# Vector work reordered in one unit of four of two attention layers, and code tiles re-timed in the last layer, of a four-layer kernel on one core

## The diff under test

In VectorE's list of both attentions, for the units with i = 2 only (0, 1, 2, 3 counted), two pieces go behind the low part of `oT`: in `b_` the third code point (two additions), and in `d_` the low part of q. In the other units nothing is moved. In the last block the due times change: signed tiles from 36.0 to 39.6 (points 3.3 apart and not 3.0), shared units from 5.5 to 4.7. No operation, wait or buffer is added or removed.

```diff
@@ grouped_attention, vector, steps
                     yield after(c, 7.95)
-                    code_points(st.sums if signed else None, dve, c, 2)
+                    if i != 2:
+                        code_points(st.sums if signed else None, dve, c, 2)
                     yield after(c, 8.0)
...
-                    if q_jobs(c) and rope:
+                    if q_jobs(c) and rope and i < 2:
                         yield after(c, 8.2)
                         q_low(q_before(c), qT[nhalf], roped[:, rots % 2], i)
                     yield after(c, 9.5)
                     if valid(c, 1):
                         dve.wait_ge(act_o, c)
                         low(oT[:, 1], ps_v[:], oT[:, 0], v_bias(c)).then_inc(dve_o, 1)
+                    if q_jobs(c) and rope and i == 2:
+                        q_low(q_before(c), qT[nhalf], roped[:, rots % 2], i)
+                    if i == 2:
+                        code_points(st.sums if signed else None, dve, c, 2)
@@ swiglu
-        TILE = 12 * 3.0
+        TILE = 12 * 3.3
         FIRST = 9.0
-        UNIT = 5.5
+        UNIT = 4.7
```

## The program it belongs to

```python
# layers 1 and 3 (layer 3 with rotary embedding and a causal mask, layer 1 with biases)
q, k, v = x_normed @ Wq, ctx @ Wk, ctx @ Wv
x = x + softmax(q k^T * scale) v @ Wo
# layer 3, feed-forward
absmax = max(|w|) per block of 64;  idx = searchsorted(bounds, w / absmax)
dq = NF4_CODE[idx] * absmax                  # for w1, w2, w3 (35 tiles of 128 x 512 in all)
x = x + (silu(x_normed @ dq1.T) * (x_normed @ dq2.T)) @ dq3.T
```

## Where the time went without the edit

| | |
|---|---|
| median of 3 runs | 1899.9 us (1897.43 to 1900.27) |
| the profiled execution's own time | 1905.6 us |
| its span, first to last instruction | 1903.6 us |
| mean granted TensorE clock | 0.963 of full speed |
| busy share of the span | PE 92%, DVE 77%, ACT 56%, POOL 57% |
| layer 1's attention (`b_`) | from about 191 to 841 us |
| layer 3's attention (`d_`) | from about 1053 to 1690 us |
| last block (`e_`) | from about 1691 us to the end |

### Its profile

The page is one execution under the profiler, slowest core; times in us unless marked ns, Lnnn a source line. Parts: engine busy times, 40 slices in busy tenths (PEclk is TensorE's granted clock), DMA queues, the critical chain, the costliest instruction groups (busy, mean ns, idle before and its releaser), DMA issues.

```text
span 1903.6 us, 26246 instructions
## 1 busy us (share of the span) xinstructions
PE 1749.8 (92%) x8645; PEld 1433.9 (75%) x8645; DVE 1461.5 (77%) x2540; ACT 1067.3 (56%) x2555; POOL 1077.0 (57%) x960
## 2 busy tenths in 40 slices
PE   6878899999999999988789899999999999989899
PEld 4656678888788888776556678888888888778777
DVE  6975699999999995578756788888888888868620
ACT  5335677787777876551453455554655555546520
POOL 7657375555655556355303476676866768536600
PEclk8888999999999999999879899999999999999999
DMA  3002112211122111130001111111111111012111
GB/s 133 1 25 77 45 45 62 67 45 50 45 62 66 46 50 39 33 92 3 23 23 56 36 37 45 50 34 39 45 45 40 39 34 40 24 50 67 57 40 39
DMA packets 54135, 88.07 MB, mean 46 GB/s; under 512 B 9008, under 2 KB 15792, under 8 KB 53744
## 3 DMA queue, kind: packets, MB, share of 16 engines
q1 hardware_dynamic: 54000, 86.39, 15.0%
HBM read 75.62 MB, written 10.75 MB: 45 GB/s over the span
## 4 chain that ended last, share of the span: by engine, by line
DVE 23%; PE 22%; issue 17%; POOLq 16%; POOL 10%; ACT 6%; DVEq 5%; DMA 1%; SPq 0%; ACTq 0%
POOLq L284 10%; DVE b_st_u L211 7%; POOLq L282 6%; PE c_ps L66 5%; PE e_ps L66 5%; DVEq L212 3%; POOL d_roped L1108 3%; PE b_ps_o L66 3%; PE b_ps_job L66 2%; ACT b_st_sign L192 2%; PE a_ps L66 1%; PE d_ps_job L66 1%; POOL d_pt_sign L281 1%; POOL d_wo L1113 1%; POOL d_wq L1113 1%
## 5 line engine op out<-in xcount | busy, mean ns | idle before, releaser
L66 PE MATMUL b_ps_o<-b_wo,b_oT 128*128 128x512 f32 x768 | 191.0, 398 | 20.3 <-DVE b_oT L1355 20.3
L66 PE MATMUL d_ps_o<-d_wo,d_oT 128*128 128x512 f32 x768 | 194.5, 402 | 12.1 <-DVE d_oT L1354 12.0
L281 POOL TENSOR_SCALAR b_pt_sign<-b_pt_sign 128x512 f32<-128x512 f32 x112 | 80.9, 722 | 204.1 <-ACT b_pt_sign L273 193.9
L66 PE MATMUL d_ps_job<-xnT,d_wq 128*128 128x512 f32 x768 | 193.9, 405 | 1.7 <-DVE d_rot_b L1364 1.6
L66 PE MATMUL b_ps_job<-xnT,b_wq 128*128 128x512 f32 x768 | 189.0, 398 | 6.3 <-DVE b_qT L1355 6.1
L66 PEld LDWEIGHTS b_ps_o<-b_wo,b_oT 128*128 128x128 f32 x768 | 145.5, 191 | 56.5 <-DVE b_oT L1355 26.5
L66 PEld LDWEIGHTS d_ps_o<-d_wo,d_oT 128*128 128x128 f32 x768 | 145.7, 192 | 51.5 <-DVE d_oT L1354 18.4
L211 DVE SCALAR_TENSOR_TENSOR b_st_u<-b_st_sign,b_st_u 128x512 f32<-128x512 bf16 x182 | 176.4, 969 | 9.5 <-issue 0.9
L1108 POOL TENSOR_TENSOR d_roped<-d_rot_a,d_rot_b 128x512 f32<-128x512 f32 x80 | 103.5, 1293 | 139.2 <-DVE d_rot_b L1364 139.2
L66 PEld LDWEIGHTS b_ps_job<-xnT,b_wq 128*128 128x128 f32 x768 | 141.8, 189 | 37.1 <-issue 8.6
L66 PEld LDWEIGHTS d_ps_job<-xnT,d_wq 128*128 128x128 f32 x768 | 143.6, 192 | 33.0 <-issue 2.5
(11 more groups left out here) (359 smaller groups left out, 4286.7 us busy)
## 6 DMA issues: line engine op xcount, KB each, us to landing
b_raw<-in_wq_dram SPq DMA_DIRECT2D x32, 256.0 KB, 2.6
b_raw<-in_wo_dram SPq DMA_DIRECT2D x32, 256.0 KB, 2.7
d_raw<-in_wq_dram SPq DMA_DIRECT2D x32, 256.0 KB, 2.6
d_raw<-in_wo_dram SPq DMA_DIRECT2D x32, 256.0 KB, 2.7
e_nat<-dequantized SPq DMA_DIRECT2D x30, 256.0 KB, 3.0
b_st_v<-in_quantized_dram SPq DMA_DIRECT2D x13, 256.0 KB, 2.9
dequantized<-b_st_u SPq DMA_DIRECT2D x13, 256.0 KB, 2.9
a_ctx_in<-in_ctx_dram SPq DMA_DIRECT2D x8, 256.0 KB, 5.1
```

Of the source, the lines that this page charges most:

```text
L66: i = pe.matmul(out, a, b, start=first and t == 0, stop=last and t == len(terms) - 1)
L281: pool.tensor_scalar(sign, sign, 0.5 * NF4_RISES[k], 0.0 if k else 0.5 * sum(NF4_RISES[:14]) - 1.0, ALU.mult, ALU.add)
```

## Expected

Taken as bounds: VectorE with ScalarE's list in `b_`, GpSimd's loop in `d_`, GpSimd's second tile in the last block. Gains of 8.0 + 0.7 + 6.2 = 14.9 us from the 1899.9 median gave 1885.0; range 1877 to 1895.

## Timing with the edit

Faster: a run takes 0.58% less time than it did.

The changed kernel takes 1889.1 us (median of 5 runs, 1888.7 to 1892.0); the kernel before took 1900.2 in runs beside it. The ratio is 0.9942, 95% interval 0.9926 to 0.9958: 11.1 us faster, where 14.9 was forecast. Its profiled execution took 1891.4 us with a span of 1889.4.

What follows compares the result with a forecast made beforehand.

Steps and rivals of the forecast that it cites:

- 8.0 forecast: `b_`: moving two additions behind the low part of `oT` gains 0.67 us in each of 12 tiles, 8.0 us.
- What has to come earlier is the maximum behind the moved pieces: `b_`: VectorE's maximum, for which ScalarE sits idle 2.98 us, must come earlier, not only TensorE's product; 0.70 us gained.
- The 0.7 for start and tail: `d_`: 0.15 us passed on at the start and 0.55 us kept in the last fours; nothing in steady state.
- 6.2 forecast: Last block: an earlier second GpSimd tile and fewer waits for `e_hid`, 3.9 + 1.2 + 1.1 = 6.2 us.
- The 3.9 us of the transfer: Last block: TensorE's 3.94 us wait behind the store and load of GpSimd's second tile goes.
- the 1.2 of the slow product: Last block: the product after that wait, partly at the lower clock, falls from 6.92 to 5.74, 1.2 us.
- I keep half, 1.1: Last block: of TensorE's 2.3 us of waits for `e_hid`, half is saved, 1.1 us.
- (a): Rival, chance 0.17: only the last block gains, VectorE's additions in `b_` are held elsewhere; 1893.7 us, or 1890.
- (e): Rival, chance 0.06: the change does nothing, moved pieces shift waits only; 1899 us.
- (c): Rival, chance 0.09: TensorE was the bound and all its waits go; 1875 us.
- (b): Rival, chance 0.12: only the attentions gain, the last block's wait turns into waits for `e_hid`; 1891.2 us.
- (d): Rival, chance 0.06: slower, both moved additions in `b_` are held for a whole GpSimd addition; 1906.2 us.

Runs made afterwards that it cites:

- e1: Kernel before with only the two sums of unit i = 2 in `b_` moved behind the low part of `oT`; ratio 0.9962, 7.2 us faster.
- e5: Changed kernel with the two sums of unit i = 2 in `b_` moved further back, behind the next unit's maximum; 1893.7 us, ratio 0.9966 to the kernel before.
- e7: Changed kernel without GpSimd's scaling of the signs in the shared tiles of `d_` (codes wrong); `d_` 611.8 us against 627.8, one execution.
- e12: Changed kernel with the scaling of shared signs in `d_` made by ScalarE instead of GpSimd, except each tile's first; 1876.5 us, ratio 0.9882 to the kernel before.
- e3: Kernel before with only the last block's two due times changed (points 3.3 apart, UNIT 4.7); ratio 0.9991, gates 141.6 us.
- e4: Kernel before with only UNIT in the last block changed to 4.7, points still 3.0 apart; ratio 0.9996, gates 143.6 us.
- e6: Changed kernel with the last block's signed-tile points due less than 2.9 us ahead of an `e_hid` put behind it; ratio to the kernel before 0.9955, gates 145.0 us.
- e10: Changed kernel with the transposes of the probabilities made twice in each unit i = 1 of `b_`; two fours 77.99 us against 77.98, one execution.
- e9: Changed kernel with VectorE's maximum taken twice in each unit i = 1 of `b_`; two fours 80.82 us against 77.98, one execution.
- e11: Changed kernel with GpSimd's low parts of the weights in `d_` put behind the next unit's rotated halves; ratio 1.0057 to the kernel before, `d_` 651.9 us.

## Afterwards

### Why the prediction was right or wrong

- **`b_`, 8.0 forecast, 7.0 measured.** The size was right: two fours went from 79.28 to 77.98, 39.64 to 38.99 each, where 39.7 to 39.0 was forecast; the pair at 1.76 where I had 1.7; e1 shows the part alone. The mechanism held too, in every second four. In the four of the rows the maximum came 0.63 us earlier behind the pair of q (5.07 to 4.44) and the next tile 0.69 (12.84 to 12.15), though VectorE's own list up to `prob` had got only 0.37 shorter (8.55 to 8.18): the rest came through ScalarE's list, as forecast, and VectorE still waits 0.82 at its end. In the other four VectorE's wait for the transposed probabilities, 0.25, vanished, and its own list is now the longer path; there the gain was 0.83 (12.07 to 11.24). What the prediction had too strong is "What has to come earlier is the maximum behind the moved pieces": in e5 it came 1.9 us earlier still, which bought 0.43 in the one four and cost 0.47 in the other. The prediction left out that the steps behind the pair meet GpSimd at other moments: L214 went from 0.69 to 1.61, while the addition ahead of it went from 1.34 to 0.68 and the wait for the transposed probabilities from 1.14 to 0.82. These nearly cancelled, which I had not worked out: that 39.0 was hit so closely is luck as far as they go.
- **TensorE's waits.** `oT` vanished as forecast. I expected small ones for q or v; 7.0 us came for q, and 5.1 for `prob`, which I hadn't named.
- **`d_`, 0.7 forecast, nothing measured.** The mechanism held: GpSimd's work is the bound, shown by e7 and e12, and TensorE's wait turned up elsewhere, at `prob`. The 0.7 for start and tail is below what `d_` varies by, so it is neither shown nor refuted.
- **Last block, 6.2 forecast, 3.4 measured.** The 3.9 us of the transfer and the 1.2 of the slow product came: the wait is gone, and the product behind it takes 5.7. GpSimd's second tile began at 1744.59, where 1754.0 less the 8.0 by which the block began earlier gives 1746.0. The step that failed is "I keep half, 1.1" of the waits for `e_hid`. They grew by 0.8, to 3.1, just over the 3 us that the prediction gave as a sign of being wrong. That is 1.9 us on the wrong side, and 0.9 us for `e_w` came where TensorE now arrives earlier, which is the rest. e3 and e4 show the two sides: UNIT alone costs 2.2 in `e_hid`, TILE gives 1.5 back. My argument counted pairs ahead of one `e_hid`; the others also got pairs ahead of them, of 2.80 us where GpSimd works beside them. That this is what holds them is read from the rows; e6 didn't confirm it.
- **The rivals.** (a) and (e) are out by the stage lengths, (c) by e10; (b) gave 1891.2 and lies near the result, but not for its reason, since the last block did gain. (d), the hold, is what e5 brought about (2.62 us for the pair, which with the scaling steps took back most of the gain in two fours): the mechanism was right, and the change stayed clear of it. The Trainium skill (SBUF — State Buffer, "Who interferes with whom") says that the loser of the two engines waits for the other's whole instruction; the ends at 0.55 and 0.56 us after GpSimd's, and the small step that ended with it in e9, agree.

### What to carry to other kernels

A long wait for X doesn't say that X sets the pace. Here two paths were nearly equally long, and what was moved further took from the one and gave to the other. Count the time in which another engine holds an engine as that engine's own work. A piece moved on such an engine changes every later meeting with the other one, so read the durations of all its instructions over a whole period, not only those of the moved one: here a few short scaling steps made up to 3.6 us between executions of `b_` with the same lists. And where one engine's total is the bound, another order gives little or costs (e11), while giving work to the engine with free time gives a lot (e12).

### What the hardware showed beside this

- A VectorE instruction on 128x8 numbers takes 0.17 us; beside a GpSimd instruction it took 1.01 (e9), so it too waits for the other's end. With the steps beside it, that made a four of `b_` 1.0 to 1.2 us longer (e4, e5, e7, e9).
- A wait makes the next product slow only sometimes. In e6 the product after a wait of 1.94 us took 7.33 us, with a granted clock of 0.77 in that stretch, so partly at 1.2 and not 2.4 GHz; the one after 0.57 us took 5.72 at 1.00, and in the changed kernel the one after 1.41 us took 5.72 as well. TensorE's timeline of e6:

```profile
1765.95 5.72 PE L66 MATMUL e_ps<-xnT,e_w 128*128 128x512 f32 x24 [0.57 <-DVE e_hid L2459]
1773.61 7.33 PE L66 MATMUL e_ps<-xnT,e_w 128*128 128x512 f32 x24 [1.94 <-DVE e_hid L2459]
```
